# Two middle blocks of a graph transformer kernel re-cut: features with aggregation, mixing with the shared expert

## The chip, the cores and the metric

One core of a Trainium2 chip runs the whole program: five engines that run their own instruction streams and meet through semaphores. TensorE (PE) does matmuls into PSUM, VectorE (DVE), ScalarE (ACT) and GpSimd (POOL) do element work, SyncE (SP) issues DMAs. The metric is the device time of one execution in microseconds. Before the change it is 1800.11 us (median of 3 runs, 1799.03 to 1802.48).

## The reference, cut to what matters

N = 1250 nodes (padded to 1280 = ten tiles of 128), 1024 features, 20000 edges.

```python
xn = layernorm(x)
h = xn @ W.T + b                                   # "features"
out = segment_sum(deg^-1/2[row] * deg^-1/2[col] * h[col], row)   # "aggregation", self edges included
mix = ((xn Wq.T) (K.T V per head) / 8) @ Wo.T      # linear attention, = xn @ M with M (1024 x 1024)
x1 = x + out + mix
n = layernorm(x1)
scores = softmax(n @ router); 4 of 8 experts by score + bias, weights normalised over the 4
y = sum_k w_k * (silu(n Wg_e) * (n Wu_e)) Wd_e     # routed, width 512
  + (silu(n Sg) * (n Su)) Sd                       # shared expert, width 256
return x1 + y
```

## The kernel before, in words

All products keep fp32 accuracy with three fp32r matmuls (`mm3`, lines 113 to 115): each operand is split into a high part (a cast on ScalarE) and a low part (raw minus high on VectorE). A tile is 128 nodes; "turned" means transposed on TensorE, because the contraction has to lie on the partitions. The program is a row of blocks, each a `Phase`: it allocates its own SBUF, PSUM and semaphores, and at its end all engines meet at a barrier and GpSimd clears the semaphores (L47 to L53). What is passed on goes through HBM or through tiles of the enclosing scope.

1. `project_kv`, `mixing_and_adjacency`: first norm, K.T V, the matrix M (to HBM), and the counts of edges per pair of tiles, AT (to HBM). The turned normed tiles xT also go to HBM. Unchanged.
2. `node_features` (p4): for each tile t, `features(t)`: 48 matmuls of 512 columns (xT times W), and `degree(t)`; VectorE and ScalarE make `hs_hi`/`hs_lo`, h scaled by deg^-1/2, kept in SBUF for all tiles.
3. `aggregate_and_mix` (p5): for each t: `aggregate(t)` (40 matmuls, counts times hs, two halves), `turn(t-1)`, `mix(t)` (48 matmuls in two halves) and `route(t-1)` (16 matmuls with 16 columns). VectorE adds both to x1, does the norm, and splits the turned tile. SP stores x1, xn (`xn2`) and the turned nT_hi and nT_lo to HBM. `xT_lo` has one buffer here, `xT_hi` two.
4. `shared_and_routing` (p6): for each t SP loads nT_hi, nT_lo and x1 back; TensorE does `gate_up(t)` (24 matmuls), `down(t-1)` (12), and a small `turn(t)` of the activations; silu is on ScalarE, the rest on VectorE. In between VectorE does the routing for all tiles: softmax, ranks, selection, counts per expert by two matmuls, positions. GpSimd then scatters the list entries to HBM by 40 indirect DMAs (L1389), one for each tile and rank, loads the list back, and TensorE turns it (L1588). The first expert's weights are loaded beside this into tiles of their own. The last thing is the gather of the first expert tile's rows (L1595).
5. `experts` (p7): 43 tiles of routed rows, gathered and scattered by GpSimd's indirect DMAs. Unchanged in its code.

The order of the work on each engine is the order in which these functions are written; nothing plans it at run time. The loops of p4 to p6 are mostly register loops (`Fori`).

Of the kernel before, what the change touches and what calls it, by code (L numbers as in the profile page):

```python
# [4 lines left out]
F32 = mybir.dt.float32  # L5
# [861 lines left out]
def node_features(nc, io, scr):  # L867

    with Phase(nc) as ctx:
        sb = lambda n, s, d: ctx.enter_context(nc.sbuf_tensor(n, s, d))  # L870
        sem = ctx.sem
        w_hi, w_lo, w_raw, w_in = scr["matrix_hi"], scr["matrix_lo"], scr["matrix_raw"], scr["wg_in"]
        xT_hi, xT_lo = sb("p4_xT_hi", [P, 2, C * T], F32R), sb("p4_xT_lo", [P, 2, C * T], F32R)
        at_hi, at_lo = sb("p4_at_hi", [T, NT * T], F32R), sb("p4_at_lo", [T, NT * T], F32R)
        bias, h_b = sb("p4_bias", [T, D], F32), sb("p4_h_b", [T, D], F32)
        ones = sb("p4_ones", [T, 2], F32R)
        small = sb("p4_small", [T, 8], F32)
        hs_hi, hs_lo, dinv = scr["hs_hi"], scr["hs_lo"], scr["dinv"]
        ph = [ctx.enter_context(nc.psum_tensor(f"p4_h{b}", [T, HALF], F32)) for b in range(4)]
        pdeg = ctx.enter_context(nc.psum_tensor("p4_deg", [T, 2], F32))  # L880
        x_in = [sem(f"p4_x_in{b}") for b in range(2)]
        at_in, at_lo_in, bias_in, ones_ready = sem("p4_at_in"), sem("p4_at_lo_in"), sem("p4_bias_in"), sem("p4_ones")
        w_hi_done, w_lo_done = sem("p4_w_hi_done"), sem("p4_w_lo_done")
        deg_mm, deg_ready, root_ready, step, dinv_ready = sem("p4_deg_mm"), sem("p4_deg"), sem("p4_root"), sem("p4_step"), sem("p4_dinv")
        h_mm, hb_done, hi_done, lo_done = sem("p4_h_mm"), sem("p4_hb_done"), sem("p4_hi_done"), sem("p4_lo_done")
        block = ctx.block()

        @block.sync
        def _(sp):
# [6 lines left out]
            def load_at(t):  # L896
                load_tile(sp, at_hi[:, :].bitcast(F32), scr["AT_hi"], t, at_in)
                with sp.If(wide > 0):
                    load_tile(sp, at_lo[:, :].bitcast(F32), scr["AT_lo"], t, at_lo_in)

            loads(0, 0)
            load_at(0)
# [3 lines left out]
            load_at(1)  # L906
            with sp.Fori(1, NT // 2) as i:
                for b in range(2):
                    t = 2 * i + b
                    sp.wait_ge(h_mm, 2 * (t - 1))  # L910
                    loads(t, b)
                    sp.wait_ge(deg_mm, t)
                    load_at(t)

            for b in range(2):
                load_tile(sp, scr["at_hi"][:, b, :].bitcast(F32), scr["AT_hi"], b, scr["at_in"][b])

        @block.scalar
        def _(act):
# [14 lines left out]
            with act.Fori(0, NT) as t:  # L934
                root(t)
                tile(t)

# [28 lines left out]

        @block.tensor
        def _(pe):
# [6 lines left out]
            def degree(t):  # L975
                pe.wait_ge(deg_ready, t + 1)
                pe.wait_ge(at_in, 16 * t + 16)
                pe.matmul(pdeg[:, :], at_hi[:, 0:T], ones[:, :], start=True, stop=False)
                with pe.If(wide > 0):
                    pe.wait_ge(at_lo_in, 16 * t + 16)  # L980
                    for j in range(NT):
                        pe.matmul(pdeg[:, :], at_lo[:, j * T:(j + 1) * T], ones[:, :], start=False, stop=False)
                for j in range(1, NT):
                    m = pe.matmul(pdeg[:, :], at_hi[:, j * T:(j + 1) * T], ones[:, :], start=False, stop=j == NT - 1)
# [23 lines left out]

EXPERTS = 8


def aggregate_and_mix(nc, io, scr):

    with Phase(nc) as ctx:
        sb = lambda n, s, d: ctx.enter_context(nc.sbuf_tensor(n, s, d))
        ps = lambda n, s: ctx.enter_context(nc.psum_tensor(n, s, F32))
        sem = ctx.sem
        m_hi, m_lo = sb("p5_m_hi", [P, C, D], F32R), sb("p5_m_lo", [P, C, D], F32R)
        m_raw = before_split(nc, "p5_m_raw", m_lo)
        at_hi, at_lo = scr["at_hi"], sb("p5_at_lo", [T, NT * T], F32R)  # L1020
        xT_hi, xT_lo = sb("p5_xT_hi", [P, 2, C * T], F32R), sb("p5_xT_lo", [P, C * T], F32R)
        x1, xn = sb("p5_x1", [T, 2, D], F32), sb("p5_xn", [T, D], F32)
        nT_hi, nT_lo = sb("p5_nT_hi", [P, C * T], F32R), sb("p5_nT_lo", [P, C * T], F32R)
        r_raw = sb("p5_r_raw", [P, C, EXPERTS], F32)
        r_parts = sb("p5_r_parts", [P, C, 2, EXPERTS], F32R)
        r_hi, r_lo = r_parts[:, :, 0, :], r_parts[:, :, 1, :]
        log_low = sb("p5_log_low", [T, EXPERTS], F32)
        stats, mv, small = sb("p5_stats", [T, 2, 6], F32), sb("p5_mv", [T, 2], F32), sb("p5_small", [T, 8], F32)
        hs_hi, hs_lo, dinv, logits = scr["hs_hi"], scr["hs_lo"], scr["dinv"], scr["logits"]
        pagg, pmix = [ps(f"p5_agg{h}", [T, HALF]) for h in range(2)], [ps(f"p5_mix{h}", [T, HALF]) for h in range(2)]  # L1030
        pT = [ps(f"p5_T{h}", [P, 4 * T]) for h in range(2)]
        plog = ps("p5_log", [T, 2, EXPERTS])
        m_in, m_hi_done, m_lo_done, r_in = [sem(f"p5_m_in{c}") for c in range(C)], sem("p5_m_hi_done"), sem("p5_m_lo_done"), sem("p5_r_in")
        at_in, at_lo_in = scr["at_in"], sem("p5_at_lo_in")
        xT_in, xT_lo_in, x_in = [sem(f"p5_xT_in{b}") for b in range(2)], sem("p5_xT_lo_in"), [sem(f"p5_x_in{b}") for b in range(2)]
        agg_mm, mix_mm = sem("p5_agg_mm"), sem("p5_mix_mm")
# [9 lines left out]
        def _(sp):  # L1046
            wide = wide_counts(sp, scr)

            def load_at_lo(t):
                with sp.If(wide > 0):  # L1050
                    if not (isinstance(t, int) and t == 0):
                        sp.wait_ge(agg_mm, 2 * t)
# [906 lines left out]
```

## Time and profile before

| | |
|---|---|
| median of 3 runs | 1800.11 us (1799.03 to 1802.48) |
| the profiled execution | 1801.2 us, its span 1799.4 us |
| TensorE busy | 1640.3 us, 91% |
| VectorE, ScalarE, GpSimd busy | 686.8, 413.7, 284.1 us |
| mean granted TensorE clock | 0.959 |
| features (p4) | 483.0 to 606.5 us |
| aggregation, mixing, second norm (p5) | to 862.5 us |
| shared expert, routing, lists (p6) | to 1007.7 us |
| experts (p7) | to the end |

The span runs from the first to the last instruction; the execution's own time is 1.8 us longer. A busy share says how much of the time an engine has work; where TensorE has none, the view of its waits names the instruction whose end it waited for. A matmul is shown longer than the distance to the next one, because they are pipelined: costs are read from the distance of the starts. The granted clock of 1.0 is 2.4 GHz.

### The profile page before, as it was taken

To read this page: it belongs to the slowest core of one execution; us is meant where nothing else is said; L and a number is where in the kernel's file an instruction comes from. 1 tells how busy PE (TensorE), PEld (TensorE's weight loads), DVE (VectorE), ACT (ScalarE), POOL (GpSimd) and SP (SyncE) were. 2 spreads that over 40 slices of the span, in tenths; PEclk is the share of its full clock that TensorE was granted. 3 is DMA by queue.
4 is the path that set the end of the run, shared out by engine and by line. 5 is a ranking of instruction groups with operands and counts; after the bars stand their busy time and mean duration, and the time that the engine had idled before them with its cause. 6 is when DMAs were issued, how large, how long until landed. Compare 5 with 4: busy or idle time off the path is not lost. (4 is left out here: it accounts for less than half of the span.)

```text
span 1799.4 us, 23837 instructions
## 1 busy us (share of the span) xinstructions
PE 1640.3 (91%) x7801; PEld 1323.7 (74%) x7802; DVE 686.8 (38%) x1332; ACT 413.7 (23%) x748; POOL 284.1 (16%) x478
## 2 busy tenths in 40 slices
PE   6999769999699889999586799999999999999996
PEld 5878645665388668887465588888888888888885
DVE  8431288666332333333521413232141515142421
ACT  3231141110211200000211313232141414142411
POOL 3111121110000000000071021212222222222221
PEclk9999889999899989999788899999999999999998
DMA  7401132222443554553667624445253636353222
GB/s 298 147 36 36 31 114 76 76 76 81 167 150 125 199 180 161 190 192 144 258 176 226 231 47 111 139 121 141 58 189 58 197 58 193 58 152 94 59 52 58
DMA packets 84986, 231.94 MB, mean 129 GB/s; under 512 B 8984, under 2 KB 32280, under 8 KB 84944
## 3 DMA queue, kind: packets, MB, share of 16 engines
q1 hardware_dynamic: 70896, 187.09, 29.7%
q0 software_dynamic: 14048, 44.29, 11.6%
q8 instruction: 26, 0.43, 0.1%
q14 instruction: 16, 0.13, 0.0%
HBM read 163.31 MB, written 70.10 MB: 130 GB/s over the span
## 5 line engine op out<-in xcount | busy, mean ns | idle before, releaser
L1772 DVE TENSOR_TENSOR p_a<-p_sg,p_u 128x512 f32<-128x512 f32 x43 | 29.6, 688 | 341.8 <-PE p_u L115 341.8
L75 ACT COPY spare<-spare 1x1 f32<-1x1 f32 x139 | 26.2, 189 | 567.7 <-PE p_g L115 163.3
L113 PE MATMUL p_y<-p_d_hi,p_aT_lo 128*128 128x512 f32 x384 | 153.6, 400 | 3.3 <-DVE p_aT_lo L1445 1.9
L115 PE MATMUL p_y<-p_d_hi,p_aT_hi 128*128 128x512 f32 x384 | 150.4, 392 | 0.0
L114 PE MATMUL p_y<-p_d_lo,p_aT_hi 128*128 128x512 f32 x384 | 150.0, 391 | 0.0
L113 PE MATMUL p_g<-p_gu_hi,p_xT_lo 128*128 128x512 f32 x344 | 139.9, 407 | 5.4 <-DVE p_gu_lo L1756 4.4
L115 PE MATMUL p_g<-p_gu_hi,p_xT_hi 128*128 128x512 f32 x344 | 135.3, 393 | 0.0
L114 PE MATMUL p_g<-p_gu_lo,p_xT_hi 128*128 128x512 f32 x344 | 135.2, 393 | 0.0
L115 PE MATMUL p_u<-p_gu_hi,p_xT_hi 128*128 128x512 f32 x344 | 134.2, 390 | 0.0
L114 PE MATMUL p_u<-p_gu_lo,p_xT_hi 128*128 128x512 f32 x344 | 134.0, 390 | 0.0
L113 PE MATMUL p_u<-p_gu_hi,p_xT_lo 128*128 128x512 f32 x344 | 134.0, 390 | 0.0
L77 POOL TENSOR_TENSOR spare<-spare 1x1 f32<-1x1 f32 x213 | 39.0, 183 | 561.1 <-DVE p_y L1777 221.9
L836 PE MATMUL p_acc<-p_row,p_col 128*128 x528 | 105.1, 351 | 4.8 <-issue 3.5
L1711 ACT CAST p_xT_hi<-p_xT 128x512 fp32r<-128x512 f32 x88 | 47.4, 589 | 235.4 <-PE p_xT L1813 235.4
L783 DVE TENSOR_SCALAR p_row<-p_nodes,p_src 128x1280 f16 x176 | 95.8, 544 | 0.0
L836 PEld LDWEIGHTS p_acc<-p_row,p_col 128*128 x528 | 52.2, 99 | 56.8 <-issue 20.7
L1777 DVE TENSOR_SCALAR p_y<-p_y,row_weights 128x512 f32<-128x512 f32 x43 | 32.3, 750 | 161.2 <-PE p_y L115 153.6
L113 PEld LDWEIGHTS p_y<-p_d_hi,p_aT_lo 128*128 128x128 f32 x384 | 72.3, 188 | 17.6 <-DVE p_aT_lo L1781 1.6
L115 PEld LDWEIGHTS p_y<-p_d_hi,p_aT_hi 128*128 128x128 f32 x384 | 72.1, 188 | 15.2
L114 PEld LDWEIGHTS p_y<-p_d_lo,p_aT_hi 128*128 128x128 f32 x384 | 72.3, 188 | 13.8
L113 PEld LDWEIGHTS p_g<-p_gu_hi,p_xT_lo 128*128 128x128 f32 x344 | 65.2, 190 | 23.0 <-DVE p_gu_lo L1756 5.9
L113 PE MATMUL p_h<-matrix_hi,p_xT_lo 128*128 128x512 f32 x160 | 65.0, 406 | 14.7 <-DMA p_xT_lo<-xT_lo 14.7
(297 smaller groups left out, 3424.4 us busy)
## 6 DMA issues: line engine op xcount, KB each, us to landing
gu_raw<-in_gate_up SPq DMA_DIRECT2D x64, 512.0 KB, 6.1
d_raw<-in_down SPq DMA_DIRECT2D x32, 512.0 KB, 6.5
p_x<-in_x SPq DMA_DIRECT2D x20, 512.0 KB, 4.3
p_xT_hi<-xT_hi SPq DMA_DIRECT2D x20, 512.0 KB, 6.3
p_xT_lo<-xT_lo SPq DMA_DIRECT2D x20, 512.0 KB, 5.9
AT_hi<-p_hi SPq DMA_DIRECT2D x10, 640.0 KB, 3.6
p_at_hi<-AT_hi SPq DMA_DIRECT2D x10, 640.0 KB, 4.0
at_hi<-AT_hi SPq DMA_DIRECT2D x10, 640.0 KB, 5.6
```

The lines of the kernel that those rows point to most:

```text
L75: return self.nc.scalar.copy(at, zero)
L77: return self.nc.gpsimd.tensor_tensor(at, zero, zero, ALU.add)
L113: pe.matmul(out, lhs_lo, rhs_hi, start=start, stop=False)
L114: pe.matmul(out, lhs_hi, rhs_lo, start=False, stop=False)
L115: return pe.matmul(out, lhs_hi, rhs_hi, start=False, stop=stop)
L783: i = nc.vector.tensor_scalar(one(row, at, j), nodes[:, :], src2[:, bass.ds(p, 1), j], None, ALU.is_equal)
L836: m = pe.matmul(acc[b][k][0:T, 0:z - a], one(col, at, j), one(row, at, j)[:, a:z], start=False, stop=False)
L1711: nc.scalar.copy(xT_hi[:, h * HALF:(h + 1) * HALF], pxT[h][:, :]).then_inc(xT_hi_done, 1)
L1772: nc.vector.tensor_tensor(a[:, :], sg[:, :], pu[:, :], ALU.mult).then_inc(a_done, 1)
L1777: nc.vector.tensor_scalar(y[:, HALF:D], py[1][:, :], scr["row_weights"][:, bass.ds(g, 1)], None, ALU.mult).then_inc(y_dve, 1)
```

## The change

The three blocks p4, p5 and p6 become two.

- `features_and_aggregate`: the features as before; then, with no barrier, all of the aggregation, tile by tile, x1 = x + aggregation stored to HBM. The first aggregation matmuls wait for `hs_lo` tile by tile. Meanwhile SP loads the first two xT tiles and M (into the storage of W), which are split here.
- `mix_share_and_route`: mixing, norm, turning, routing matmuls and the shared expert, unrolled over the ten tiles; the shared expert runs three tiles behind (`LAG`) for tiles 0 to 4 and after the loop for tiles 5 to 9 (`KEPT`). The turned tiles stay in SBUF (rings of five), so do the x1 tiles, to which mixing and shared expert are added in place. PSUM banks are shared: `py[1]` is `pT[1]`, and gate/up has one bank, later two.
- the lists: instead of the 40 scatters, the list is a sum of 40 one-hot products (lane one-hot, 128 x 128, turned, times slot one-hot, 128 x 3 x 64, weighted with token, weight high part and weight low part), in eight chunks of five. VectorE makes the one-hots, GpSimd multiplies two of the three weightings.
- the first expert's weights are loaded into the storage of M after the last mixing.

```diff
 def features_and_aggregate(nc, io, scr):              # was node_features
@@ sync, behind the loads of the features
+            for t in range(2):
+                load_counts(t)
+                load_x(t)
             for b in range(2):
+                sp.wait_ge(h_mm, 2 * (NT - 2 + b) + 2)
+                load_tile(sp, xT_hi[:, b, :].bitcast(F32), scr["xT_hi"], b, scr["xT_first"][b])
+                load_tile(sp, xT_lo[:, b, :].bitcast(F32), scr["xT_lo"], b, scr["xT_first"][b])
+            for c in range(C):
+                sp.dma_start(w_raw[:, c, :], scr["M"][c, :, :]).then_inc(scr["m_in"][c], 16)
...
+                if t + 2 < NT:
+                    sp.wait_ge(agg_mm, 2 * t + 2)
+                    load_counts(t + 2)
+                sp.wait_ge(agg_added, 2 * t + 2)
+                sp.dma_start(scr["x1"][t, :, :], x1[:, t % 2, :]).then_inc(x1_out[t % 2], 16)
+                if t + 2 < NT:
+                    sp.wait_ge(x1_out[t % 2], 16 * (t // 2) + 16)
+                    load_x(t + 2)
@@ vector
+            for t in range(NT):
...
+                    nc.vector.scalar_tensor_tensor(x1[:, t % 2, at], pagg[h][:, :], dinv[:, t:t + 1], x1[:, t % 2, at], ALU.mult, ALU.add).then_inc(agg_added, 1)
+                if t < C:
+                    split(nc, None, dve, w_raw[:, t, :], w_hi[:, t, :], w_lo[:, t, :], None, 0, m_hi_done, m_lo_done, t)
@@ tensor, aggregate(t, h)
                 for j in range(NT):
+                    if t == 0 and h == 0:
+                        pe.wait_ge(lo_done, 2 * j + 2)
                     pe.matmul(pagg[h][:, :], counts(at_hi[:, t % 2, :], j), hs_lo[:, j, col], start=j == 0, stop=False)
 def mix_share_and_route(nc, io, scr, out):            # was aggregate_and_mix and shared_and_routing
@@ gpsimd
+            for s in range(NT - KEPT):
+                pool.wait_ge(y_done, 2 * s + 2)
+                pool.dma_start(y_dram[s, :, :], x1[:, s % RING, :]).then_inc(y_out[s % RING], 16)
+                pool.wait_ge(y_out[s % RING], 16)
+                pool.dma_start(x1[:, s % RING, :], scr["x1"][s + RING, :, :]).then_inc(x1_more[s], 16)
...
-                    pool.indirect_dma_start(out=scr["lists"], out_offset=bass.IndirectOffsetOnAxis(ap=row_i[0:rows, n:n + 1].bitcast(U32), axis=0),
-                                            in_=entry[0:rows, t, k, :], in_offset=None).then_inc(scattered, 16)
+            for c in range(TOP * NT // CHUNK):
+                if c >= 2:
+                    pool.wait_ge(listed, c - 1)
+                pool.wait_ge(slot_found, c + 1)
+                at, shape = slice(c * CHUNK, (c + 1) * CHUNK), [T, 2, CHUNK, SLOTS]
+                nc.gpsimd.tensor_tensor(slot_hot[c % 2][:, 0:2, :, :], slot_one[:, c % 2, :, :].unsqueeze(1).to_broadcast(shape),
+                                        entry[:, 0:2, at].unsqueeze(3).to_broadcast(shape), ALU.mult).then_inc(slot_two_done, 1)
@@ scalar
+            for t in range(NT):
+                if t:
+                    turned_high(t - 1)
+                s = t - LAG
+                if 0 <= s < NT - KEPT:
+                    silu(s)
+                    spare()                            # a Sqrt on one element
+                root(t)
+                if 0 <= s < NT - KEPT:
+                    a_high(s)
+                if t == 0:                             # splits of the shared expert's weights
...
+            silu(first)
+            turned_high(NT - 1)
+            a_high(first)
             act.wait_ge(exp_in, 1)
             nc.scalar.activation(ez[:, :, :], sc[:, :, :], ACT.Exp).then_inc(exp_done, 1)
+            for s in range(first + 1, NT):
+                silu(s)
+                a_high(s)
@@ vector
+            for t in range(NT):
+                s = t - LAG
+                add_mix(t, 0)
+                if t:
+                    turned_low(t - 1)
+                if 0 < s <= NT - KEPT:
+                    add_down(s - 1)
+                if 0 <= s < NT - KEPT:
+                    activate(s)
+                i = add_mix(t, 1)
+                norm_stats(t, i)
+                if t:
+                    take_logits(t - 1)
+                if 0 <= s < NT - KEPT:
+                    a_low(s)
+                if t == 0:                             # splits of the shared expert's weights
...
+            def slots_of(c):
+                if c >= 2:
+                    dve.wait_ge(listed, c - 1)
+                    dve.wait_ge(slot_two_done, c - 1)
+                nc.vector.tensor_tensor(slot_one[...], ..., ALU.is_equal).then_inc(slot_found, 1)
+                nc.vector.tensor_tensor(lane_hot[...], ..., ALU.is_equal).then_inc(lane_done, 1)
+                dve.wait_ge(slot_found, c + 1)
+                nc.vector.tensor_tensor(slot_hot[c % 2][:, 2, :, :], ..., ALU.mult).then_inc(slot_third_done, 1)
+            # behind the chains of softmax, selection, counts and positions, with
+            # activate(first + 1) behind the selection, activate(first + 2) behind the positions:
+            slots_of(0)
+            slots_of(1)
+            add_down(first + 2)
+            activate(first + 3)
+            slots_of(2)
+            a_low(first + 3)
+            slots_of(3)
+            slots_of(4)
+            add_down(first + 3)
+            activate(first + 4)
+            slots_of(5)
+            a_low(first + 4)
+            slots_of(6)
+            slots_of(7)
+            add_down(first + 4)
@@ tensor (first = NT - KEPT = 5)
+            for t in range(NT):
+                s = t - LAG
+                mix(t, 0)
+                if t:
+                    turn(t - 1)
+                if 0 < s <= first:
+                    down(s - 1)                        # its half 1 waits for nT_lo_done of tile t - 1
+                if 0 <= s < first:
+                    gate_up(s)
+                mix(t, 1)
+                if t:
+                    route(t - 1)
+                if 0 <= s < first:
+                    turn_a(s)
+            gate_up(first)
+            turn(NT - 1)
+            turn_a(first)
+            down(first)
+            route(NT - 1)
+            gate_up(first + 1)
+            turn_a(first + 1)
+            down(first + 1)
...
+            gate_up(first + 2)                         # behind the two count matmuls
+            turn_a(first + 2)
+            down(first + 2)
+            gate_up(first + 3)
+            list_rows(0)                               # 5 matmuls, 128 x 192
+            turn_a(first + 3)
+            list_rows(1)
+            down(first + 3)
+            gate_up(first + 4)
+            list_rows(2)
+            list_rows(3)
+            turn_a(first + 4)
+            list_rows(4)
+            down(first + 4)
+            for n in range(5, TOP * NT // CHUNK):
+                list_rows(n)
```

## Rows read from the trace of the kernel before

**Rows 1.** The page's first part: busy us, share, instructions of each engine.

```profile
PE 1640.3 (91%) x7801; PEld 1323.7 (74%) x7802; DVE 686.8 (38%) x1332; ACT 413.7 (23%) x748; POOL 284.1 (16%) x478
```

**Rows 2.** Windows: stretch, length, each engine's busy us, granted clock, DMA share, GB/s.

```profile
606.50:862.50 256.00, 235.62 (x1121) 197.62 (x1120) 88.02 (x206) 24.25 (x54) 1.12 (x1) 0.95 0.51 181
862.50:1007.70 145.20, 97.64 (x384) 77.47 (x384) 42.93 (x110) 29.55 (x52) 42.27 (x51) 0.83 0.68 215
```

**Rows 3.** TensorE's waits, 606.5 to 1008: total us, times, longest.

```profile
PE p_gu L113 <- DMA p_nT_lo<-nT_lo: 21.2, 3, 10.4
PE p_gu L113 <- DVE p_gu_lo L130: 12.8, 1, 12.8
PE p_agg L1186 <- PEq L47: 7.3, 1, 7.3
...
PE p_mix L113 <- issue: 4.0, 1, 4.0
```

**Rows 4.** Timeline of TensorE: start us, us, engine, line, operation, count.

```profile
789.79 2.43 PE L1192 MATMUL p_agg<-hs_hi,at_hi 128*128 128x512 f32 x10
792.06 1.03 PE L1215 MATMUL p_T<-ident,p_xn 128*128 128x128 f32 x8
792.85 0.48 PE L113 MATMUL p_mix<-p_m_hi,p_xT_lo 128*128 128x512 f32 x1
...
843.72 0.17 PE L1227 MATMUL p_log<-p_r_parts,p_nT_lo 128*128 128x16 f32 x1
...
845.42 0.48 PE L113 MATMUL p_mix<-p_m_hi,p_xT_lo 128*128 128x512 f32 x1
```

**Rows 5.** Timeline of TensorE, a restart behind a wait.

```profile
898.53 0.69 PE L1565 MATMUL p_aT<-ident,p_a 128*128 128x128 f32 x2 [3.22 <-DVE p_a L1434]
898.87 0.78 PE L113 MATMUL p_gu<-p_gu_hi,p_nT_lo 128*128 128x512 f32 x1
...
904.14 0.46 PE L113 MATMUL p_gu<-p_gu_hi,p_nT_lo 128*128 128x512 f32 x1
```

**Rows 6.** Timeline, end of the features and start of the aggregation.

```profile
610.01 1.45 DVE L961 SCALAR_TENSOR_TENSOR hs_lo<-p_h_b,dinv,hs_hi 128x512 f32 x2 [0.45 <-ACT hs_hi L931]
...
613.81 4.28 PE L1186 MATMUL p_agg<-hs_lo,at_hi 128*128 128x512 f32 x10 [7.31 <-PEq L47]
```

**Rows 7.** Timeline, last add of the shared stage.

```profile
1001.00 0.69 DVE L1441 TENSOR_TENSOR p_y<-p_y 128x512 f32<-128x512 f32 x1 [0.62 <-PE p_y L115]
```

**Rows 8.** DMA issues: what, queue, count, KB each, median us to landing.

```profile
out_x<-p_y SPq DMA_DIRECT2D x10, 512.0 KB, 7.4
```

**Rows 9.** Groups of instructions: busy us, mean ns, idle before.

```profile
L1389 POOL DMA_INDIRECT lists<-r_entry,r_row_i x40 | 38.7, 968 | 46.9 <-DVE r_entry L1520 35.0 <-issue 11.9
```

**Rows 10.** Timeline of VectorE, the routing chain.

```profile
884.51 0.23 DVE L1465 TENSOR_REDUCE r_sum<-r_exp 128x10 f32<-128x80 f32 x1
...
885.59 0.83 DVE L1474 TENSOR_TENSOR r_gt<-r_scores 128x640 f32<-128x640 f32 x1
...
890.15 0.19 DVE L1482 TENSOR_SCALAR r_sel<-r_rank 128x80 f32<-128x80 f32 x1
...
893.35 0.33 DVE L1493 COPY r_within<-p_count 128x160 f32<-128x160 f32 x1
...
897.78 0.24 DVE L1507 TENSOR_TENSOR r_pos<-r_pos,r_base 128x80 f32<-128x80 f32 x1
```

**Rows 11.** Timeline of ScalarE, a table load and the silu behind it.

```profile
883.96 1.28 ACT L1414 ACT_TABLE_LOAD   x1
885.26 0.39 ACT L1414 ACTIVATE p_sg<-p_gu 128x256 f32<-128x256 f32 x1
```

**Rows 12.** Timeline, GpSimd and VectorE side by side.

```profile
228.16 1.23 DVE L718 TENSOR_TENSOR p_w_lo<-matrix_raw,p_w_hi 128x1024 fp32r<-128x1024 f32 x1 [0.77 <-ACT p_w_hi L127]
...
229.50 2.39 POOL L590 TENSOR_TENSOR p_w_lo<-matrix_raw,p_w_hi 128x1024 fp32r<-128x1024 f32 x1 [5.01 <-ACT p_w_hi L127]
...
230.74 2.23 DVE L718 TENSOR_TENSOR p_w_lo<-matrix_raw,p_w_hi 128x1024 fp32r<-128x1024 f32 x1 [1.36 <-ACT p_w_hi L127]
```

More of the change, by code:

```diff
@@ L936, in _ @@
                 tile(t)
+            act.wait_ge(h_mm, 2 * NT)
+            for c in range(C):
+                split(nc, act, None, w_raw[:, c, :], w_hi[:, c, :], None, scr["m_in"][c], 16, m_hi_done, None, c)
         @block.vector
@@ L1191, in aggregate @@
                 for j in range(NT):
[L1192 removed]
+                    m = pe.matmul(pagg[h][:, :], counts(at_hi[:, t % 2, :], j), hs_hi[:, j, col], start=False, stop=j == NT - 1)
                 m.then_inc(agg_mm, 1)
[L1195 to L1208 removed]
@@ L1401, in _, with root, turned_high @@
         def _(act):
-            carrier = Carrier(nc, scr, act, "scalar")
+            split(nc, act, None, r_raw[:, :, :], r_hi, None, r_in, 16, r_hi_done, None, 0)
+            def root(t):
+                act.wait_ge(var_ready, t + 1)
+                nc.scalar.activation(small[:, 1:2], small[:, 0:1], ACT.Sqrt).then_inc(std_ready, 1)
+            def turned_high(t):
+                if t >= RING:
+                    act.wait_ge(gu_mm, t - RING + 1)
+                for h in range(2):
+                    act.wait_ge(nT_mm, 2 * t + h + 1)
+                    nc.scalar.copy(nT_hi[:, t % RING, half(h)], pT[h][:, :]).then_inc(nT_hi_done, 1)
@@ L1456, in _ @@
+            first = NT - KEPT
+            activate(first)
+            turned_low(NT - 1)
+            a_low(first)
+            dve.wait_ge(consts, 6)
             nc.vector.tensor_scalar(tri[:, :, :], tri_i[:, :, :], 0.0, None, ALU.is_gt)
@@ new lines, in turn, with route @@
+            def turn(t):
+                pe.wait_ge(xn_ready, t + 1)
+                if t:
+                    pe.wait_ge(nT_lo_done, 2 * t)
+                if t > LAG:
+                    pe.wait_ge(y_done, 2 * min(t - LAG, NT - KEPT))
+                for c in range(C):
+                    m = pe.transpose(pT[c // 4][:, (c % 4) * T:(c % 4 + 1) * T], xn[:, c * P:(c + 1) * P], scr["ident"][0:T, 0:T])
+                    if c % 4 == 3:
+                        m.then_inc(nT_mm, 1)
+            def route(t):
+                if t == 0:
+                    pe.wait_ge(r_lo_done, 1)
+                else:
+                    pe.wait_ge(log_done, t)
+                pe.wait_ge(nT_lo_done, 2 * t + 2)
+                for c in range(C):
+                    both = r_parts[:, c, :, :].rearrange("p k e -> p (k e)")
+                    pe.matmul(plog[0:T, 0:2 * EXPERTS], nT_lo[:, t % RING, tok(c)], both, start=c == 0, stop=False)
+                    m = pe.matmul(plog[0:T, 0:2 * EXPERTS], nT_hi[:, t % RING, tok(c)], both, start=False, stop=c == C - 1)
+                m.then_inc(log_mm, 1)
```

752 lines of the change are left out of this document (323 added, 429 removed).

## The prediction

> **What bounds the kernel now.** I read the page's busy line first, then the windows by stage, then TensorE's waits inside the stages that the diff touches. The page has TensorE busy for 91% of the span [rows 1]: the program is a chain of TensorE work, and any other engine or transfer counts only where TensorE stands. The windows show where it stands. In 606.5 to 862.5 (aggregation, mixing, second norm) it is busy 235.6 of 256.0 us; in 862.5 to 1007.7 (shared expert, routing, lists) 97.6 of 145.2 us, at a mean granted clock of 0.83 [rows 2]. The expert stage behind 1007.7 is left as it is by the diff, the stages before 606.5 too. So the sum is about one stretch of 401.2 us.
>
> TensorE's waits in that stretch have eleven rows with 68.0 us in all; the large ones are 21.2 us for the turned tiles on their way back from HBM, 12.8 us for the split of the shared expert's weights at the opening of that block, 7.3 us at the border between the two middle blocks and 4.0 us for a reload of the single `xT_lo` buffer, which the view calls issue [rows 3].
>
> The work itself: ten 512-column matmuls start 2.27 us apart from the next group, 0.227 us each; a turn of one tile is 0.79 us; its routing matmuls 1.70 us [rows 4]. The stretch holds 400 aggregation, 480 mixing, 240 gate/up and 120 down matmuls: 1240 x 0.227 = 281.5 us, and with ten turns, ten routings and twenty small turns some 27.5 us more: 309 us. 401.2 - 309 - 68 leaves 24 us. That is the lower clock: after a wait of 3.22 us twelve matmuls follow in 5.27 us (0.44 us apart, the granted clock at the 1.2 GHz level) before they are back at 0.23, a loss of 2.5 us, and about nine such restarts would make up the 24 [rows 5]. So at most 92 us are to be had here; TensorE's work is not cut at all.
>
> **The change, part by part.** *Features and aggregation in one block.* The border of 7.3 us goes, but what is late next is close behind it: the aggregation needs `hs_lo` of the last tile, done at 611.46, 5.0 us after the last feature matmul, and the new order can do nine matmuls (2.0 us) before it [rows 6]. So TensorE waits about 3 us instead of 7.3, and restarts slowly as before, perhaps half as long (I take 1 us of loss, bounds 0 and 2.5). All 400 aggregation matmuls then run in one piece: 611.5 + 90.8 - 2.0 + 1 = 701.3. SP has 1.6 MB per tile to move in 9.1 us (counts, x in, x1 out), 183 GB/s, about the 181 GB/s that the stretch moved before [rows 2]; x for tile t+2 waits for the store of t, 7.4 us to landing at worst of its kind [rows 8], against 13.6 us until it is read: no wait. Loading and splitting `M` lies beside the aggregation.
>
> *The new border.* It was free of TensorE's work before too (between p5 and p6); it now follows the aggregation. From the last add's start to the next block's first matmul it was 6.7 us at the border before the experts, store and clearing included [rows 7]. 701.3 + 0.2 + 6.7 = 708.2.
>
> *Mixing, norm and shared expert in one block.* The turned tiles stay in a ring of five, so the 21.2 us of reloads go, with three of the slow restarts; the weights' split (12.8 us) now lies under the mixing of tiles 0 and 1; the 4.0 us go with the second `xT_lo` buffer. Work up to the last mixing matmul: 20 halves x 24 x 0.227 = 109.0, nine turns 7.1, eight routings 13.6, five down 13.6, five gate/up 27.2, small turns 1.2: 171.7 us. To it I add 2.5 us for the first restart; 2.7 us once, because VectorE does the ten weight splits (7.4 us) between norm 0 and `turned_low(0)`, so that `route(0)` is late, and 1 us of clock behind it; and 0.7 us five times, because `down`'s second half now waits for `turned_low`, which stands behind `add_mix` and a bn_stats on VectorE while TensorE has 0.8 + 1.4 us to fill: 3.5 us. The stores of y and reloads of x1 go over POOL, one tile's round trip some 7 + 7 us and two issues, against 22 to 28 us until the tile is needed [rows 8]. 171.7 + 9.7 = 181.4; the last mixing matmul ends at 889.6.
>
> *The tail.* Before, 40 scatters of 0.97 us at 1.27 us distance lay on POOL [rows 9] and, in time, under ten tiles of shared expert. Now five tiles (5 x 8.4 = 42 us) are left to cover the whole of routing and lists, in an order written by hand, and VectorE and TensorE wait for each other in turn. From the last mixing matmul (0): `route(8)`, `gate_up(5)`, `turn(9)` to 8.0; silu behind a table load of 1.28 us [rows 11], a, its turn and split until 11.4; down, `route(9)` to 15.9; maxima and an exp behind another load, 18.6. The softmax-to-selection chain is 884.51 to 890.34, 5.8 us: 24.4 [rows 10]. Only then does VectorE make a of tile 6, whose gate/up ended at 21.3: TensorE stands 3.5 us and more, down(6) comes at the lower clock (5.1 us) and the counts at 31.9. Counts to positions are 893.35 to 898.02, 4.7 us: 36.6. Add of tile 6, a of 7, slots and lanes: 41.6; the entries 43.5. Then eight chunks. A chunk is 0.48 + 0.83 + 0.48 us on VectorE (320, 640 and 320 elements, the 640 as in [rows 10]) and 640 elements on POOL, 1.5 us at 2.39 us for 1024 [rows 12]. Beside POOL's tensor_tensor the same VectorE operation took 2.23 instead of 1.23 us: it ended 1.08 us after POOL's [rows 12]. So I count them one after the other: 3.3 us a chunk, 26 us for eight, bounds 1.8 (nothing excluded) and 3.3. Between them lie adds and activations of tiles 7 to 9 (5.2 us), and chunk 4 waits for `list_rows(2)`, which TensorE issues only after `gate_up(9)`: about 6 us. The 40 list matmuls (192 columns) I take at 0.11 us each as the 16-column routing matmuls, 4 us in all, bounds 0.1 and 0.23; only those of the last chunk are exposed. 43.5 + 26.4 + 5.2 + 6 + 2.5 for the last reads is 83.6; add 2 us of clock. Then the border, 5.5 us from there, and 1.5 us for more semaphores to clear: 92.6. The first expert matmul comes at 889.6 + 92.6 = 982.2 in place of 1007.7.
>
> A rule on the table loads speaks against the change: the Trainium skill (ScalarE: Activation LUTs, What ACT_TABLE_LOAD costs) gives about 2.66 us for each switch, a drain of 1.38 us included. The row here has 1.28 us and the next activation starts at its end [rows 11]; by the skill's figure the three switches on the tail's path would cost 4.2 us more. I go by the row.
>
> Sum: 982.2 - 1007.7 = -25.5 us. The profiled execution took 1801.2 us (span 1799.4 plus 1.8); the median of the runs shown, 1800.1, is 1.1 below. The forecast is 1800.1 - 25.5 = 1774.6 us, with 1.4 more for the many small waits that I didn't count: 1776.
>
> **The rivals.** *The tail is covered after all* (chance 0.22). If POOL and VectorE don't exclude each other and the clock holds, the chunks are 14 us and not 26, chunk 4's wait shrinks little and the clock terms of tail and block (5 us) fall: 1776 - 12 - 5 = 1759. For it: POOL's multiply may fall beside operations that read PSUM, and before only some pairs collided [rows 12]. Against: all three VectorE operations of a chunk read SBUF twice, as the one that was held did.
>
> *The tail ends at the lower clock* (0.09, slower than before). TensorE stands for 1 to 4 us between nearly all groups from 8 to 80, and each restart costs up to 2.5 us [rows 5]. If it stays at the 1.2 GHz level through the whole tail, five gate/ups and four downs more cost 0.2 x (120 + 48) = 34 us, less 3 that the sum has, most of it on the chain: 1776 + 31 = 1807. It decides from 24 us of loss on. Against: in the shared stage before, waits of this size still left a clock of 0.83 [rows 2]. The Trainium skill (TensorE: Matmul & The Clock Gate, A second HAM failure mode: psum-queue depth-cycling) states that micro-idles between groups of matmuls can make the clock oscillate between its levels; that would be this case.
>
> *The round trip of x1 over POOL is late* (0.12). VectorE's `add_mix(t,0)` then holds `turned_low` and all behind it. If each of two legs takes 12 us instead of 7, tiles 5 to 9 come 1 to 3 us late, and with restarts that is 5 x 3 = 15 us: 1791. For it: POOL waits for each landing in turn; against: the DMA engines are less loaded without the reloads.
>
> *Most of the gain is eaten with no change left* (0.04): both of the last in part, 1799 to 1802.
>
> **How the numbers follow.** Forecast 0.53, its own range 1766 to 1787 (the chunks' bounds, 1 to 4 us of clock at each of four places). From 1757 to 1799 the range takes in the covered tail and the late x1, and leaves out the slow tail and what is beyond the covered one. 0.2% is 3.6 us, about what a measurement of this kernel can tell. Faster: 0.53 + 0.22 + 0.12 = 0.87; same 0.04; slower 0.09.
>
> **What would show it.** No TensorE wait for turned tiles; one border after some 701 us, not two around 606 and 862; a wait of 3 us at 608.5; the last mixing matmul near 890; first expert matmul near 982; in the tail a TensorE wait over 3 us ahead of the small turn of tile 6, and VectorE's `lane_hot` or third multiply over 1.2 us where POOL's runs. The forecast is wrong if the tail is under 75 or over 105 us, or if TensorE waits for x1 or for instructions in the now unrolled code.

## The result and the profile after

Median 1790.38 us (1789.38 to 1790.73, 4 runs) against 1800.64 us for the kernel before, measured beside it (1799.03 to 1802.48, 4 runs): ratio 0.9942, interval 0.9925 to 0.9959. The change takes 10.3 us off. The forecast had 24.6 us; the time itself, forecast as 1776, lies inside the range of 1757 to 1799.

The busy line of the page after, and the windows of the four stretches (length, then each engine's busy us with its instructions, TensorE's granted clock, share of the DMA engines, GB/s): features, aggregation, the block of mixing and shared expert up to the last mixing matmul, and the tail up to the first expert matmul.

```profile
PE 1650.4 (92%) x7839; PEld 1322.9 (74%) x7840; DVE 710.3 (40%) x1351; ACT 414.2 (23%) x736; POOL 263.2 (15%) x453
...
484.50:615.30 130.80, 127.97 (x590) 104.86 (x590) 42.20 (x105) 20.68 (x63) 0.00 (x0) 0.98 0.46 162
615.30:708.35 93.05, 93.05 (x391) 74.42 (x391) 23.35 (x27) 8.40 (x8) 0.00 (x0) 0.98 0.57 193
714.31:902.80 188.49, 183.69 (x872) 150.23 (x873) 73.87 (x166) 34.78 (x63) 6.53 (x11) 0.97 0.35 129
902.80:995.57 92.77, 62.40 (x273) 49.56 (x272) 53.07 (x130) 9.09 (x17) 15.98 (x16) 0.83 0.29 108
```

TensorE is now nearly always busy up to 902.8 (it was 235.6 of 256.0 us in the stretch that ended at 862.5 before, [rows 2]), and yet that point comes late. The timeline of TensorE after, only rows with a wait ahead of them (in brackets, with what ended it), shows that most waits are the ones forecast:

```profile
615.26 0.51 PE L1073 MATMUL p_agg<-p_hs_lo,p_at_hi 128*128 128x512 f32 x1 [2.83 <-DVE p_hs_lo L1009]
714.31 0.77 PE L115 MATMUL p_mix<-matrix_hi,xT_lo_ring 128*128 128x512 f32 x1 [5.96 <-PEq L49]
741.36 0.25 PE L1552 MATMUL p_log<-p_r_parts,p_nT_lo 128*128 128x16 f32 x1 [1.59 <-DVE p_nT_lo L1344]
811.65 0.47 PE L115 MATMUL p_T<-p_d_hi,p_aT_lo 128*128 128x512 f32 x1 [0.59 <-DVE p_nT_lo L1344]
...
926.27 0.44 PE L1576 MATMUL p_aT<-ident,p_a 128*128 128x128 f32 x2 [2.80 <-DVE p_a L1356]
927.88 0.80 PE L115 MATMUL p_y<-p_d_hi,p_aT_lo 128*128 128x512 f32 x1 [1.17 <-DVE p_aT_lo L1360]
943.03 0.50 PE L115 MATMUL p_y<-p_d_hi,p_aT_lo 128*128 128x512 f32 x1 [2.36 <-DVE p_aT_lo L1360]
972.15 0.69 PE L1576 MATMUL p_aT<-ident,p_a 128*128 128x128 f32 x2 [3.76 <-DVE p_a L1356]
982.86 0.78 PE L1629 MATMUL p_log<-r_slot_hot,r_lane_hot 128*128 128x192 f32 x5 [2.32 <-DVE r_slot_hot L1492]
995.57 1.94 PE L1870 MATMUL p_xT<-ident,rows 128*128 128x128 f32 x8 [11.93 <-PEq L49]
```

No row waits for turned tiles on their way back from HBM, for x1 or for the split of weights: the 21.2, 12.8 and 4.0 us of [rows 3] are gone, and nothing of their size stands in their place. What came instead is in the work itself. The aggregation after, ten matmuls in a row (start, length, line):

```profile
640.52 2.50 PE L1079 MATMUL p_agg<-p_hs_hi,p_at_hi 128*128 128x512 f32 x10
642.85 2.50 PE L1073 MATMUL p_agg<-p_hs_lo,p_at_hi 128*128 128x512 f32 x10
645.18 2.50 PE L1079 MATMUL p_agg<-p_hs_hi,p_at_hi 128*128 128x512 f32 x10
```

Ten matmuls start 2.33 us after the ten before them, at the full granted clock; before it was 2.27 [rows 4]. The median distance of two 512-column matmuls, by stretches of 40 us, is 0.233 to 0.237 us from 240 us to the tail, and 0.227 between 120 and 240 us and behind 1000. Before it was 0.227 in all of these, except in the matrices and the features, 0.229 to 0.230. Even code that the diff leaves as it was (the matrices, from 255 us on) went from 0.229 to 0.235. The medians lie a little off the means, because longer and shorter distances alternate. The mean of the undisturbed distances (those under 0.26 us) after is 0.2332 to 0.2334 in matrices, features, aggregation, mixing and gate/up alike; before it was 0.2290 in matrices and features and 0.2269 to 0.2284 in the other three.

One thing did change there without a line of it being touched: `dinv` and `logits` left the outer scope, and the tiles allocated behind them moved down by 384 bytes (the two `matrix` tiles, allocated from the other end, stayed; the later stages have other neighbours as well). The start addresses, as remainders by 256 bytes (weights, then moving tile of the large matmuls):

```
                    before            after
first block         160 / 160         32 / 32
matrices            160 / 224         32 / 224
features            160 / 224         32 / 224
aggregation         160 / 160         32 / 160
mixing              160 / 160         32 / 224
shared gate/up      0 / 0             128 / 96
experts             0 / 0             128 / 128
```

### The profile page after: what moved, and what is told of

It reads as the page before. It is cut to its first block and busy times, and to the rows that moved or that the text cites. A ratio compares the mean times of both kernels' runs of the same rounds, so it can differ in the third digit from the quotient of the medians.

```text
span 1787.5 us, 23519 instructions
## 1 busy us (share of the span) xinstructions
PE 1650.4 (92%) x7839; PEld 1322.9 (74%) x7840; DVE 710.3 (40%) x1351; ACT 414.2 (23%) x736; POOL 263.2 (15%) x453
## 5 line engine op out<-in xcount | busy, mean ns | idle before, releaser
L115 PE MATMUL p_y<-p_d_hi,p_aT_lo 128*128 128x512 f32 x364 | 148.7, 408 | 9.6 <-DVE p_aT_lo L1360 8.2
L117 PE MATMUL p_y<-p_d_hi,p_aT_hi 128*128 128x512 f32 x364 | 144.4, 397 | 0.0
L116 PE MATMUL p_y<-p_d_lo,p_aT_hi 128*128 128x512 f32 x364 | 143.2, 393 | 0.0
L77 ACT COPY spare<-spare 1x1 f32<-1x1 f32 x120 | 22.6, 188 | 375.7 <-PE p_g L117 163.3
L115 PE MATMUL p_h<-matrix_hi,xT_lo_ring 128*128 128x512 f32 x160 | 65.1, 407 | 14.7 <-DMA xT_lo_ring<-xT_lo 14.7
```

What stands on the lines that cost most here:

```text
L77: return self.nc.scalar.copy(at, zero)
L115: pe.matmul(out, lhs_lo, rhs_hi, start=start, stop=False)
L116: pe.matmul(out, lhs_hi, rhs_lo, start=False, stop=False)
L117: return pe.matmul(out, lhs_hi, rhs_hi, start=False, stop=stop)
```

## The experiments

**The addresses by themselves.** A kernel with nothing but matmuls, every pair of start addresses in steps of 32 bytes; and the same with two other engines at work.

```
+for s in range(16):
+    for v in range(16):
+        for c in range(8): for a, b in ((1, 0), (0, 1), (0, 0)):
+            pe.matmul(ps[v % 2], w[a][:, s*8 + c*128 : +128], m[b][:, v*8 + c*1024 : +512], ...)
```

> This kernel leaves the whole computation out: it copies rows of x to the output and runs 256 groups of 24 matmuls (128x128 weights, 512 columns, in the order lo-hi, hi-lo, hi-hi of the real kernel), one group for each pair of start addresses, weights at 0, 32, ... 480 bytes from a multiple of 512 and moving tiles at 0, 32, ... 480 bytes. Theory A (the addresses of TensorE's operands set the distance of two matmuls): groups in which both tiles have the same remainder, and those at 0, show 0.227 us from start to start, the pairs of the changed kernel (weights 288 with moving 480, 288 with 416, 128 with 352) 0.233 to 0.237, the pair 160 with 480 of the kernel before 0.229. Theory B (the other engines' or the transfers' traffic, or the shape of the code, sets it): all 256 groups show one distance, about 0.227.

> The same 256 groups, with VectorE multiplying and ScalarE copying 2048 elements without a pause beside them. Theory A: the same table as without them, within 0.001 us. Theory B: every group is slower, 0.233 or more, whatever its addresses.

The 256 groups fall into three classes, by one number: the moving tile's start minus the weights' start, as a remainder by 256 bytes. The mean distance of two matmuls, read behind the first few of each group:

```
difference     0        64       32, 96, 128, 160, 192, 224
alone          0.2272   0.2288   0.2323 to 0.2344
beside others  0.2272   0.2288   0.2323 to 0.2344
```

Four rows of the first kernel's TensorE timeline, twenty matmuls each: weights 288 with moving 288, 288 with 480 (matrices, features and mixing after), 288 with 416 (aggregation after) and 160 with 480 (features before).

```profile
876.68 4.72 PE L59 MATMUL ps<-m,w 128*128 128x512 f32 x20
...
910.09 4.83 PE L59 MATMUL ps<-m,w 128*128 128x512 f32 x20
...
898.87 4.83 PE L59 MATMUL ps<-m,w 128*128 128x512 f32 x20
...
553.45 4.74 PE L59 MATMUL ps<-m,w 128*128 128x512 f32 x20
```

Less the last one's own 0.40, over 19 distances: 0.2274, 0.2332, 0.2332 and 0.2284 us. These are the distances of the two real kernels (the means above) to within 0.001 us, from addresses alone. Theory A holds, except that a difference of 64 lies between the classes wherever it occurs. B falls for VectorE and ScalarE, since they changed no group; GpSimd and transfers were not at work beside these groups, and for them the aligned kernel below decides. The Trainium skill (SBUF — State Buffer, Who interferes with whom) gives TensorE two SBUF read ports, one for the moving operand and one for the weights, and calls them independent; by that alone the table would have one value, and it has three. That no other engine slows it, as the same section has it, the second kernel agrees with.

**The addresses in the real kernels.** Unused tiles and nothing else: in the changed kernel five, so that every operand starts at a multiple of 512 bytes; in the kernel before one of 128 bytes, which gives its matrices and features the changed kernel's 32 / 224, or one of 64, which makes both 224.

```
+ sbuf_tensor("pad0", [P, 56])                    # aligned: and pad1 [P, 120] at the right side,
                                                  # pad2 [P, 96], pad3 [P, 40], pad4 [P, 72]
+ sbuf_tensor("pad0", [P, 32])                    # before_pad
+ sbuf_tensor("pad0", [P, 16])                    # before_aligned
```

> The changed kernel with five unused tiles put between the others, so that every operand of its large matmuls starts at a multiple of 512 bytes. Theory A: 0.227 us between two matmuls from 240 us on, which over some 560 us of such work gives back 14 to 16 us: 1774 to 1777 us; the aggregation ends at 701 to 703, the first expert matmul comes at 980 to 983. Theory B: the distance stays at 0.2335 and the time within 1 us of 1790.

> The kernel before with one unused tile of 128 bytes ahead of all, which gives its stages up to 606 us the remainders of the changed kernel (weights 288, moving 480). Theory A: matrices and features (from 240 to 606 us, some 340 us of such work) go from 0.229 to 0.2335, 5 to 7 us: 1805 to 1808 us; aggregation and mixing, where both tiles shift alike, stay at 0.227. Theory B: 1800 to 1801 and 0.229 throughout.

> The kernel before with one unused tile of 64 bytes, after which the weights and the moving tiles of every large matmul have the same remainder by 256 bytes. By the grid (0.2288 us at a difference of 64, 0.2272 at 0) some 850 matmuls of the matrices and the features gain 1.6 ns each, 1.4 us: 1797.5 to 1798.5 us. Then the change is worth 17 to 18 us between two kernels whose addresses cost nothing (1780.3 for the changed one), not 10. If more than the addresses were behind the slower matmuls of the changed kernel, this one would gain nothing, 1799.4.

Aligned: 1780.30 us (1779.85 to 1780.66), 0.9898 of before (0.9883 to 0.9913). The same three rows of its aggregation:

```profile
640.53 2.43 PE L1080 MATMUL p_agg<-p_hs_hi,p_at_hi 128*128 128x512 f32 x10
642.80 2.43 PE L1074 MATMUL p_agg<-p_hs_lo,p_at_hi 128*128 128x512 f32 x10
645.07 2.43 PE L1080 MATMUL p_agg<-p_hs_hi,p_at_hi 128*128 128x512 f32 x10
...
986.26 1.94 PE L1872 MATMUL p_xT<-ident,rows 128*128 128x128 f32 x8 [11.89 <-PEq L49]
```

2.27 us for ten again, and the median is 0.227 in every stretch up to 960, with all engines and transfers at work as before: B is out. The first expert matmul comes 9.3 us earlier: 1.4 in front of the features, 2.6 in them, 2.4 in the aggregation, 3.6 in the loop, less 0.8 in the tail. The first and the last of these are no larger than the scatter between traces: the five later kernels with aligned tiles and the same borders up to there begin their features at 483.2 to 484.4 us, this one at 483.1, the one after at 484.5. The 8.6 us in the three stages are clear of it. Between the profiled executions it is 1789.4 to 1780.5 us, and by the two ratios to the kernel before 0.44% or 7.9 us: five unused tiles are worth most of what the whole change was. The expected 1774 to 1777 was too low. Features, aggregation and loop gained what their 480, 400 and 600 matmuls by 6 to 7 ns say; the 384 of the matrices gave 0.9 us instead of 2.7, and the tail, where other waits end last, nothing.

Kernel before with 128 bytes: 1803.66 against 1799.35, ratio 1.0024 (1.0015 to 1.0034): slower by 4.3 us, 5 to 7 expected. Its features take 123.67 us from first to last matmul in place of 122.13, its matrices' median goes to 0.231 to 0.236, and aggregation and mixing stay at 0.227, as only A has it. With 64 bytes: ratio 0.9996 (0.9987 to 1.0004), which doesn't tell the expected 1.4 us from nothing; in the trace the features take 121.29 us, and the median in matrices and features goes from 0.229 to 0.227. Between the two aligned kernels the change is worth 1 - 0.9898 / 0.9996 = 0.98% or 17.6 us, by the two intervals some 3 us either way.

**Which pair of tiles.** hi and lo tiles with different starts, A and X at a multiple of 512, B and Y 32 d bytes behind.

```
+ a = k % 2; b = 1 - a if crossed else a
+ pe.matmul(ps, w[a][a*d*8 + ...], m[b][b*d*8 + ...])
```

> It leaves the whole computation out, as the grid does. Weights A and moving tile X start at a multiple of 512 bytes, weights B and moving tile Y 32 d bytes behind one (d from 0 to 7). Straight groups alternate A with X and B with Y: the two tiles of one matmul differ by 0, but while X streams the weights of the next, B, are loaded, 32 d away. Crossed groups alternate A with Y and B with X: one matmul's tiles differ by 32 d, while the weights loaded beside the streaming tile have its own remainder. Theory I (the load of the next weights and the streaming tile get in each other's way): straight groups take 0.233 to 0.234 us for d of 1 and 3 to 7 (0.2288 at one of 2 and 6), crossed ones 0.227 throughout. Theory J (the difference of a matmul's own two tiles counts): the other way about.

```profile
36.71 5.60 PE L61 MATMUL ps<-m,w 128*128 128x512 f32 x24
...
202.76 5.61 PE L61 MATMUL ps<-m,w 128*128 128x512 f32 x23
...
225.64 5.68 PE L61 MATMUL ps<-m,w 128*128 128x512 f32 x24
```

In a straight group both matmuls have tiles that agree (A with X, B with Y), in a crossed one neither has. TensorE's timeline for d = 0, then d = 4 straight, then d = 4 crossed: 0.226, 0.237 and 0.230 us. Over all d the straight groups took 0.232 to 0.237 and the crossed ones 0.230 to 0.233; only d = 0 took 0.227. I fell in between: the distance of a straight group is longer than a crossed one's at most d, but the crossed ones are not free, and J is no better. What is shown is the practical part: all four tiles have to agree. Which of the accesses meet, and why 256 bytes, stays open. So does one group that the rule misses: the shared expert's down matmuls took 0.229 to 0.236 in the aligned kernel too, though both their tiles are aligned; at 120 matmuls that is half a microsecond.

**What sets the tail's end.** Three single edits of the aligned kernel.

```
 early_lists                     counts_first                 vector_lists
-gate_up(first + 4)             -down(first + 1)              -pool: slot_hot[:, 0:2] <- slot_one * entry[0:2]
 list_rows(2)                    counts (two matmuls)         -dve:  slot_hot[:, 2]   <- slot_one * entry[2]
 list_rows(3)                   +down(first + 1)              +dve:  slot_hot[:, 0:3] <- slot_one * entry[0:3]
+gate_up(first + 4)
```

> The aligned kernel with the list matmuls of chunks 2 and 3 ahead of the gate/up of tile 9 instead of behind it. VectorE waits 8.2 us for them before chunk 4. Theory C (VectorE's chain of chunks and its waits for the lists set the tail's end): that wait falls to 2 us or less, chunks 4 to 7 and the last reads come 4 to 6 us earlier, less what VectorE then waits for the gate/up of tile 9: 1776 to 1778. Theory D (TensorE's own work sets the end, the waits of VectorE lie beside it): within 1 us of 1780.3.

> The aligned kernel with the two counting matmuls ahead of the down matmuls of tile 6 instead of behind them. VectorE waits 5.7 us for the counts. Theory C: positions, picks and the first chunks come 5 us earlier, but the add of tile 6 then holds VectorE until its down is through, so that of the 5.7 us some 1 to 2 are left in the tail: 1778 to 1779.5. Theory D: 1780.3 within 0.7 us.

> The aligned kernel with all three weightings of a chunk on VectorE, in one multiply of 960 elements, and none on GpSimd. Theory E (VectorE's and GpSimd's multiplies exclude each other, as the row of 1.55 us for 320 elements beside GpSimd's says): a chunk takes 0.40 + 0.74 + 1.15 = 2.3 us on VectorE in place of 2.6, the tail is not longer than before: 1778 to 1780.5. Theory F (they run side by side, and the 1.55 us is only a record of waiting on something else): VectorE's work of a chunk grows from 1.7 to 2.3 us, 0.6 x 8 = 5 us later: 1783 to 1785.

1778.98, 1780.95 and 1778.78 us against 1802.44 on their chip: ratios 0.9866 (0.9848 to 0.9884), 0.9885 (0.9869 to 0.9902) and 0.9868 (0.9851 to 0.9885), where the aligned kernel had 0.9898 on another. The intervals overlap. In the traces the aligned kernel takes 93.95 us from the last mixing to the first expert matmul, these 91.31, 91.86 and 90.83: 2 to 3 us less. That is not much above the scatter: from the last mixing matmul to the gather's issue, with the same code, the kernel after took 83.5 us, the aligned one 84.2 and late_one below 82.9, and the three edits 81.3 to 82.2. The profiled execution of counts_first was also the fastest of its four, 1778.2 against a median of 1780.95. So no single edit settles C against D by its time. What the traces do show is why each gives so little: in early_lists VectorE's wait for chunk 4 fell from 8.1 to 2.66 us, and one of 2.61 for the activation of tile 9 came up behind it. One edit alone mostly finds the next wait.

vector_lists also tells how the two engines share. First a chunk of the kernel after, VectorE and then GpSimd, then one of vector_lists:

```profile
954.02 0.48 DVE L1489 TENSOR_TENSOR r_slot_one<-r_slot,r_lanes 128x320 f32<-128x320 f32 x1
954.42 0.82 DVE L1490 TENSOR_TENSOR r_lane_hot<-r_lane,r_lanes 128x640 fp32r<-128x640 f32 x1
955.16 1.55 DVE L1492 TENSOR_TENSOR r_slot_hot<-r_slot_one,r_entry 128x320 fp32r<-128x320 f32 x1
...
954.65 1.70 POOL L1237 TENSOR_TENSOR r_slot_hot<-r_slot_one,r_entry 128x640 fp32r<-128x640 f32 x1 [5.00 <-DVE r_slot_one L1489]
```

```profile
937.41 0.48 DVE L1483 TENSOR_TENSOR r_slot_one<-r_slot,r_lanes 128x320 f32<-128x320 f32 x1
937.81 0.82 DVE L1484 TENSOR_TENSOR r_lane_hot<-r_lane,r_lanes 128x640 fp32r<-128x640 f32 x1
938.54 1.15 DVE L1486 TENSOR_TENSOR r_slot_hot<-r_slot_one,r_entry 128x960 fp32r<-128x960 f32 x1
```

320 elements cost VectorE 0.48 us, but 1.55 beside GpSimd's multiply, ending 0.36 us after it. With nothing on GpSimd the whole chunk is 2.2 us on VectorE (937.41 less 935.19, the starts of two chunks) instead of 2.6 (947.32 less 944.70). Theory E holds. The Trainium skill (SBUF — State Buffer, Who interferes with whom) states it as an exclusive lock between GpSimd's reads and a VectorE operation with two SBUF inputs, and that the first to start keeps it: for VectorE the trace agrees, down to `lane_hot`, which started first and kept its 0.82 us. How long GpSimd was held meanwhile no row tells: its multiply took 1.70 to 1.78 us in all eight chunks, and `lane_hot` ran into each of them.

**The tail rewritten.** All three edits, and VectorE's picks and chunks placed where it had waited.

```
+PE:  .. turn_a(6) counts down(6) | gate_up(7) turn_a(7) down(7) L0 | gate_up(8) L1 turn_a(8) down(8)
+     L2 L3 | gate_up(9) L4 turn_a(9) L5 down(9) L6 L7
+DVE: .. add(6) picks entries a(7) c0 c1 add(7) c2 a(8) c3 add(8) c4 c5 a(9) c6 c7 add(9) last reads
```

> The aligned kernel with the three edits of the tail together (weightings on VectorE alone, counts ahead of the down matmuls of tile 6, list matmuls of two chunks ahead of each gate/up instead of behind) and VectorE's picks, entries and chunks put where it waited. Each edit alone took 2 to 3 us off the tail. Theory C (VectorE's chain with its waits for lists and counts sets the tail): worked out along VectorE from the last mixing matmul, the last list read comes 67 to 70 us after it instead of 83: the tail is 79 to 83 us instead of 94, the time 1767 to 1771 us. Theory D (TensorE's own work and its lower clock set it): the tail stays above 88 us, 1775 or more.

1765.66 us, ratio 0.9795 (0.9782 to 0.9809); the tail is 78.41 us. That is 15.5 us under the aligned kernel's and a little less than the 79 to 83 us worked out from rows; D had it above 88. C holds, and this run decides it. TensorE's waits in the second half of the tail:

```profile
941.25 0.50 PE L115 MATMUL p_y<-p_d_hi,p_aT_lo 128*128 128x512 f32 x1 [0.92 <-DVE p_aT_lo L1355]
953.17 0.50 PE L115 MATMUL p_y<-p_d_hi,p_aT_lo 128*128 128x512 f32 x1 [0.38 <-DVE p_aT_lo L1355]
957.67 0.78 PE L1622 MATMUL p_log<-r_slot_hot,r_lane_hot 128*128 128x192 f32 x5 [0.94 <-DVE r_slot_hot L1484]
970.16 1.94 PE L1864 MATMUL p_xT<-ident,rows 128*128 128x128 f32 x8 [11.71 <-PEq L49]
```

The waits there are down to 0.4 to 1 us; the border of 11.7 us is what remains.

**The border.** GpSimd clears a block's semaphores in the next block instead of between the two: the last block's 64 only, in the aligned kernel, and those of all four borders (47, 42, 28, 64), in the reordered one.

```
 def __exit__(self, *error):
     self.opened.__exit__(*error)
-    self.clear()                   # a block of its own: pool.sem_clear(s) for each s
+    self.nc.late = self.sems
 next block, gpsimd:
+    clear_late(nc, pool)
```

> The aligned kernel, whose GpSimd clears the 64 semaphores of the block of mixing, shared expert and lists in the block of the experts, behind its first gather, instead of between the two blocks. Theory G (the clearing, about 0.09 us for each semaphore, is most of the border: 5.3 us behind the block with 28 semaphores and 8.6 behind that with 64): 5 to 6.5 us less between the lists' last read (or the gather's issue) and the first expert matmul, 10.9 us become 4.5 to 6: 1774 to 1775.5. Theory H (the border is the landing of the gather of 512 KB and the loading of the next block's instructions, the clearing lies beside them): the first expert matmul comes at most 1.5 us earlier, 1779 to 1780.5.

> The reordered kernel with the late clearing at all four borders (47, 42, 28 and 64 semaphores). Theory G: 0.09 us x 181 = 16 us less than the reordered kernel, less what the other blocks' first loads take of it: 12 to 16 us, 1752 to 1758. Theory H: within 5 us of the reordered one.

late_one: 1775.93 us, 0.9853 (0.9838 to 0.9868). GpSimd and TensorE at the border, after and then late_one:

```profile
985.12 0.18 POOL L1240 COPY from_cell<-from_rows 128x1 int32<-128x1 int32 x1 [2.75 <-DVE row_weights L1515]
985.93 1.03 POOL L1652 DMA_INDIRECT rows<-xn,from_cell  x1 [0.64 <-POOL from_cell L1240]
```

```profile
975.51 0.18 POOL L1262 COPY from_cell<-from_rows 128x1 int32<-128x1 int32 x1 [2.75 <-DVE row_weights L1537]
976.33 1.03 POOL L1674 DMA_INDIRECT rows<-xn,from_cell  x1 [0.64 <-POOL from_cell L1262]
...
981.37 1.94 PE L1893 MATMUL p_xT<-ident,rows 128*128 128x128 f32 x8 [7.34 <-PEq L52]
```

From the gather's issue to the first expert matmul it was 995.57 - 985.93 = 9.64 us (9.74 in the aligned kernel) and is 5.04: 4.6 us less for 64 semaphores, 0.072 each; 5 to 6.5 were expected, from 0.09 each. G holds with a smaller price, H falls. Of the 5.04 us left the gather itself takes 4.2 from issue to landing, so 0.072 is what the clearing cost here, and at least what it takes. late_all: 1751.60 us (1750.33 to 1752.29), 0.9716 (0.9702 to 0.9729): 14.1 us under the reordered kernel; the first expert matmul comes 12.6 us earlier for 181 semaphores, 0.070 each. Border by border the features begin 6.2 us earlier for 89 semaphores, the border to the mixing is 2.0 us shorter for 28, and gather to first expert matmul 4.3 us for 64: 0.067 to 0.073 each. late_all is the fastest version that was run, 2.8% under the kernel before and 2.3% under the changed one by the ratios.

## Why the prediction went wrong

The sum on the profiled execution of before was 1801.2 - 25.5 = 1775.7; the profiled execution after took 1789.4. Point by point, positions in us:

| step of the prediction | forecast | after | aligned |
|---|---|---|---|
| features begin | 483.0, as before | 484.5 | 483.1 |
| wait for `hs_lo` | 3 | 2.83 | 2.85 |
| features and aggregation, length | 218.3 | 223.9 | 218.8 |
| border to the mixing | 6.9 | 6.0 | 5.9 |
| mixing to its last matmul | 181.4 | 188.5 | 184.9 |
| tail | 92.6 | 92.7 | 93.6 |
| first expert matmul | 982.2 | 995.6 | 986.3 |
| rest | 791.7 | 791.9 | 792.4 |

Columns "after" and "aligned" are differences of rows of those traces, rounded. The tail is counted here from the end of the last mixing matmul, in the experiments from its start, 0.4 us earlier.

**The step that failed** is the one that priced work at "0.227 us each" and took the stages ahead of 606.5 as left as they are. It was read off rows of before [rows 4] and was right for those tiles at those addresses; the change moved the tiles. After it these matmuls were 0.233 us apart. Of the 13.4 us by which the first expert matmul is late, 9.3 went when the addresses alone were set right, 8.6 of them clear of the scatter. The mechanism of the gain was right: the waits that were to go went, and with the addresses set right the first expert matmul lands at 986.3. That the time itself fell into the stated range owes nothing to this step: the range was wide enough to hold the error.

**The other 4.1 us.** The border and the stretch ahead of it give 0.4 back, the tail has 1.0, and the loop 3.5 over its forecast in the aligned kernel. There the first restart of the clock cost 1.45 us (2.5 in the sum). The second, behind the wait ahead of `route(0)`, cost 3.4 (1 in the sum): 1.2 in `route(0)` itself, whose 16 matmuls took 2.86 us where the other seven took 1.70, and 2.2 in the mixing behind it. The waits were 1.9 + 0.5 + 3 x 0.59 + 0.95 = 5.1 us (6.2 in the sum). What the sum left out is the change from one group of matmuls to the next: 0.09 us, 16 times, and some 1.3 us around the second halves of the down matmuls. That makes 3.0 of the 3.5; 0.5 us I can't assign.

**The tail came out right by errors that cancel.** Chunks took 2.6 us, not 3.3: 5.6 us less over eight. I had added GpSimd's time to all of VectorE's, where `lane_hot` and GpSimd's start overlap. Against it the waits for lists were 8.2 and 2.4 us, not 6, another of 2.5 us stood ahead of the activation of tile 8, and the border was 10.5 us from the last read, not 7: the gather is issued on GpSimd first (1.9 us), and the clearing of 64 semaphores lies behind it. TensorE waited 2.80 us ahead of the small turn of tile 6, where over 3 was to be seen.

**The rivals.** The tail at the lower clock did not come: its mean granted clock was 0.83, as in the shared stage before [rows 2]. The down matmuls of tiles 6 to 9 did run partly at the 1.2 GHz level (behind the wait of 2.80 us, 0.43 us apart), but the gate/ups recovered. The Trainium skill (TensorE: Matmul & The Clock Gate, A second HAM failure mode: psum-queue depth-cycling) was the page behind that rival; the trace shows the two levels alternate in the tail, and the tail all the same at its forecast length; what the restarts cost there no run separates. x1 over GpSimd was not late: no wait of VectorE or TensorE for it shows. The table loads took 1.28 us each, as the row had it [rows 11], but the two that the sum put on the tail's path were not on it: ScalarE issues each load before it waits for the activation's input, and the three loads of the tail had ended 3.1 to 5.4 us before their activations, which waited for TensorE or VectorE. That the measured 1790.4 is near the 1791 that I gave the late x1 is chance; none of the rivals was the one that happened.

## What to carry to other kernels

Removing a small tile can move all that are allocated behind it. Before comparing two versions whose bound is TensorE, print the start addresses of weights and moving tiles, make them agree by 256 bytes, and read the distance of ten matmuls in unchanged code first: where that differs, the addresses, or something else that is not the edit, are in the difference. Semaphores can be cleared in the next block, beside its work, and lists between engines are best placed by where the later engine waits, and all at once: here three single moves gave 2 to 3 us each at most, and all of them with VectorE's order rewritten 15.5.

## What the hardware showed unexpectedly

- 512-column matmuls with 128x128 fp32r weights start 0.2272 us apart where moving tile and weights start at the same remainder by 256 bytes, 0.2288 at a difference of 64, and 0.2323 to 0.2344 at the others, with or without VectorE and ScalarE beside them. Why is not shown. hi and lo tiles that differ among themselves cost 0.230 to 0.237.
- Clearing semaphores on GpSimd between two blocks cost 0.067 to 0.073 us for each; 64 of them were 4.6 us of a border.
- A VectorE operation on two SBUF tiles took 1.55 us instead of 0.48 beside a GpSimd multiply, and ended 0.36 us after it. With the multiply on VectorE too, the chunk got shorter, 2.2 us instead of 2.6.
